# Another order of the merge products in the delta stage of a two-layer kernel

**Profiler page.** One profiled execution on the slowest core, in us unless ns is written; L12 is line 12 of the kernel. 1 busy time (PEld: TensorE's weight loads), 2 busy tenths in 40 slices (PEclk: granted clock), 3 DMA queues, 4 the chain that ended last, 5 costly groups with the idle time before them and its releaser, 6 DMA issues. The chain is left out here.

```text
span 1501.0 us, 30933 instructions
## 1 busy us (share of the span) xinstructions
PE 1394.7 (93%) x10224; PEld 1024.7 (68%) x10224; DVE 1092.6 (73%) x2693; ACT 795.3 (53%) x2335; POOL 751.6 (50%) x1035
## 2 busy tenths in 40 slices
PE   3679999999999999999999999998799889988996
PEld 2347787787877777778777787777655455556674
DVE  4579789897898978989789898896454556744445
ACT  0647757677586775867758677574311035521121
POOL 0536666756667567575675756754500022324132
PEclk9999999999999999999999999999999999997999
DMA  1220211202122021221221212201011092001413
GB/s 42 82 69 23 56 33 49 73 23 56 34 53 68 22 57 40 45 70 22 56 45 48 62 23 56 41 23 21 1 67 42 11 343 67 2 1 53 138 53 116
DMA packets 128652, 82.14 MB, mean 55 GB/s; under 512 B 92304, under 2 KB 110992, under 8 KB 128496
## 3 DMA queue, kind: packets, MB, share of 16 engines
q1 hardware_dynamic: 125152, 72.93, 17.9%
q0 software_dynamic: 2256, 6.18, 1.2%
q10 hardware_dynamic: 1088, 1.05, 0.2%
HBM read 62.38 MB, written 17.74 MB: 53 GB/s over the span
## 5 line engine op out<-in xcount | busy, mean ns | idle before, releaser
L903 DVE SCALAR_TENSOR_TENSOR dr_acc<-dr_pp,dr_wh,dr_acc 128x509 f32<-128x509 f32 (+2 forms) x384 | 277.7, 744 | 67.9 <-ACT dr_acc L763 61.9
L1122 PE MATMUL dr_pp<-xnT,dr_wh 128*128 128x512 f32 x512 | 240.5, 603 | 12.1 <-DMA dr_wh<-in_w_head 5.4
L718 POOL TENSOR_TENSOR dr_ds<-dr_dl,dr_hs 128x512 f32<-128x512 f32 x48 | 50.6, 1054 | 226.9 <-ACT dr_dl L866 226.9
L1122 PEld LDWEIGHTS dr_pp<-xnT,dr_wh 128*128 128x128 f32 x512 | 93.4, 192 | 95.5 <-issue 75.7
L763 ACT ACTIVATE dr_acc<-dr_pp,dr_wh 128x512 f32<-128x512 f32 x128 | 86.4, 691 | 104.8 <-PE dr_pp L1122 99.1
L1277 PE MATMUL dr_pp<-dr_wo,xn 128*128 128x256 f32 x512 | 123.0, 384 | 4.1 <-issue 4.1
L1154 PE MATMUL dr_pp<-dr_wh,xnT 128*128 128x256 f32 x512 | 119.0, 381 | 0.0
L1277 PEld LDWEIGHTS dr_pp<-dr_wo,xn 128*128 128x128 f32 x512 | 94.5, 192 | 21.7 <-issue 11.4
L1154 PEld LDWEIGHTS dr_pp<-dr_wh,xnT 128*128 128x128 f32 x512 | 95.5, 191 | 12.8 <-issue 1.0
L730 POOL TENSOR_TENSOR xn<-xn,dr_zs 128x512 f32<-128x512 f32 x64 | 81.6, 1274 | 43.9 <-DVE xn L1097 43.9
L874 ACT ACTIVATE xn<-xn 128x128 f32<-128x128 f32 x256 | 75.9, 305 | 39.7 <-DVE xn L1097 37.5
(11 more groups left out here) (291 smaller groups left out, 3606.1 us busy)
## 6 DMA issues: line engine op xcount, KB each, us to landing
dr_rows<-gt_rows SPq DMA_DIRECT2D x64, 256.0 KB, 3.8
dr_wh<-in_w_head SPq DMA_DIRECT2D x16, 776.0 KB, 5.9
ex_w<-in_moe SPq DMA_DIRECT2D x18, 608.0 KB, 13.0
dr_wo<-in_w_out SPq DMA_DIRECT2D x16, 256.0 KB, 2.8
dr_sorted_x<-ex_zero SPq DMA_DIRECT2D x1, 3999.0 KB, 30.0
so_xt<-dr_sorted_x SPq DMA_DIRECT2D x3, 1032.0 KB, 10.6
m_w<-in_moe SPq DMA_DIRECT2D x8, 384.0 KB, 3.1
dr_blocks_l<-dr_nl SPq DMA_DIRECT2D x128, 16.0 KB, 1.7
```

The source lines that it names most:

```text
L903: ins = dve.scalar_tensor_tensor(acc[q][:, back:], flat(ps)[:, 0:S - back], wh[at.ps][:, col:col + 1], acc[q][:, back:], ALU.mult, ALU.add)
L1122: mm = pe.matmul(flat(ps), wh[at.ps][:, w0:w0 + P], k.xnT[:, kt, b * S:(b + 1) * S], start=(kt == 0), stop=(kt == KT - 1))
```

**Timings so far.**

- time, median of 3: 1502.11 us
- profiled execution, its span: 1502.76 us, 1501.0 us
- TensorE (PE) busy: 1394.7 us, 93%
- VectorE (DVE) busy: 1092.6 us, 73%
- ScalarE (ACT) busy: 795.3 us, 53%
- GpSimd (POOL) busy: 751.6 us, 50%
- PE busy from 600 to 700 us, granted clock: 99.17 us, 1.00
- DVE, ACT busy from 600 to 700 us: 87.58 us, 72.98 us
- idle of PE ahead of the second products of levels 1 and 2 (L1202), until a transpose of `xb` (L1062) had ended: 3.3 us, 13 times, from 200 to 1000 us
- start of y0, y4, solve0, update0 in one head: 607.77, 615.91, 617.81, 621.23 us
- one transpose of `xa` or `xb`: 0.30 us
- `a0` or `a1` on DVE: 0.68 us

**Reference program.**

```python
def step(St, inp):
    q_t, k_t, v_t, g_t, b_t = inp
    St = St * jnp.exp(g_t)[..., None, None]
    v_old = jnp.einsum('bhk,bhkv->bhv', k_t, St)
    delta = (v_t - v_old) * b_t[..., None]
    St = St + k_t[..., None] * delta[:, :, None, :]
    o = jnp.einsum('bhk,bhkv->bhv', q_t, St)
    return (St, o)
...
mixed = jax.nn.silu(_causal_conv1d(hidden_states @ w_qkv, conv_w))
...
core = _gated_delta_rule(q, k, v, g, beta)
...
core = core * jax.lax.rsqrt(var + EPS) * norm_weight
core = core * jax.nn.silu(z)
return core.reshape(Bb, Ss, VDIM) @ w_out
```

**Patch.** Only the list ORDER changes: where the merge steps of the two halves stand in it. No operation, shape or buffer changes. On TensorE, merge products that stand next to each other with no other matmul between them make one stretch. Within a head the stretches of before are (v0 v1 y0), (v2), (y2), (v4 y1 y4), (v3), (y3), (v5), (y5); those of after are (v0 v1 y0), (y1 v2), (v3 y2), (y3 v4), (v5 y4), (y5).

```diff
--- before.py
+++ after.py
@@ -332,11 +332,12 @@
 ORDER = """
 tapa1+ conv0+ conv_r0+ tapb1+ am2++ conv3+ core_r3+++ tapc1+ conv2+ scaty++ tapa0+ silu1+ project3+++ tapb0+ gap2+
 conv_r3+ tapc0+ queries0+ silu0+ tapa3+ v0++ tapb3+ yz+ conv_r2+ v1++ tapa2+ dexp0+ y0++ project_r3+++ m0++
-qsq0+ conv5+ gap3+ tapc3+ v2++ dexp1+ tapb2+ keys1+ silu3+ tapc2+ ds0++ y2++ a0++ conv_r5+ xa0++ keys0+ scatx++ loadwo+++ m2++
-m1++ nscal+ gram0+ tapa5+ silu2+ v4++ tapb5+ a2++ y1++ xb0++ ds1++ keys_r1+ tapc5+ y4++ a1++ queries1+ keys_r0+ row2+
-mt0+ factor0++ v3++ m4++ at0+ solve0++ xa1++ ksq0+ tapa4+ conv4+ oz0++ a4++ tapb4+ y3++ qsq1+ st0++ update0++ row3+
-loadw++ o0++ m3++ corev0++ output0++ tapc4+ dl0++ mt1+ gram1+ rhs1++ ksq1+ recall1++ am3++ mt2+ gram2+ conv_r4+ nl0+ v5++
-dexp2+ nl1+ gath+ ds2++ nl2+ gram3+ dexp3+ mt3+ solve1++ a3++ at1+ recallq1++ oz1++ nl3+ dl1++ conv6+ xb1++ m5++
+m1++ qsq0+ conv5+ gap3+ tapc3+ y1++ v2++ dexp1+ tapb2+ keys1+ silu3+ tapc2+ ds0++ v3++ a0++ a1++ conv_r5+ xa0++ y2++ m2++
+keys0+ scatx++ loadwo+++ nscal+ gram0+ tapa5+ silu2+ m3++ xa1++ a2++ tapb5+ y3++ v4++ xb0++ ds1++ keys_r1+ tapc5+
+a3++ queries1+ m4++ v5++ y4++ keys_r0+ row2+ mt0+ factor0++ at0+ solve0++ ksq0+ tapa4+ conv4+ oz0++ a4++ tapb4+ qsq1+
+st0++ update0++ row3+
+loadw++ o0++ corev0++ output0++ tapc4+ dl0++ mt1+ gram1+ rhs1++ ksq1+ recall1++ am3++ mt2+ gram2+ conv_r4+ nl0+ 
+dexp2+ nl1+ gath+ ds2++ nl2+ gram3+ dexp3+ mt3+ solve1++ at1+ recallq1++ oz1++ nl3+ dl1++ conv6+ xb1++ m5++
 update1++ st1++ factor1++ row0 at2+ square0++ conv7+ tapa7+ silu4+ y5++ rhs2++ corev1++ recall2++ silu5+ o1++
 output1++ at3+ qs1++ tapb7+ core0++ factor2++ conv_r7+ row1 tapa6+ solve2++ tapc7+ conv_r6+ recallq2++ tapb6+ a5++
 oz2++ gate3+ lane0+ core_r0++ lane1+ update2++ tapc6+ dl2++ output2++ corev2++ lane2+ gathr+ qs2++ vals0+ lane3+
```

**Outcome.** The kernel now needs 5.8% more time.

The changed kernel takes 1586.72 us (median of 4 runs, 1582.79 to 1591.23) against 1502.87 us for the kernel before on the same chip. The ratio is 1.058, with a 95% interval of 1.0549 to 1.0612: the kernel is 84 us slower. The profiled execution took 1588.73 us, its span is 1587.0 us.

What follows compares the result with a forecast made beforehand. TensorE was taken to bound the delta stage. New waits of 2.6 us less 0.8 us saved gave 1.8 us a head, 28 us in sixteen; taking somewhat less, it forecast 1527 us, range 1507 to 1543 us.

Steps and rivals of the forecast that it cites:

- TensorE bounds the stage, so every wait counts: Delta stage: TensorE is busy 99.17 of 100 us, so a head costs what it issues plus each wait.
- y2 would wait about 0.5 us for the transposes behind a1: Ahead of y2: xa0 behind a1 on VectorE takes 2.2 us against 1.7 us of TensorE work, 0.5 us a head.
- 1.8 us of waiting ahead of v5 and solve0: Ahead of v5 and solve0: ScalarE's steps after y3 take 4.1 us, TensorE has 2.3 us of filler; 1.8 us a head.
- 0.3 us for the filler taken from behind solve0: Moving y3 and v5 removes filler from the chains through dl, ds and rhs: perhaps 0.3 us a head.
- 0.28 us saved for each stretch fewer, 9 us in all: Merge products on TensorE: each stretch fewer saves 0.28 us, two a head save 0.56 us, 9 us in all.
- the one ahead of y4 that is gone: Ahead of y4: the 0.25 us wait for the transposes of xb0 may go too, saving 4 us.
- The sum: Per head: 2.6 us of new waits less 0.8 us saved is 1.8 us, 28 us in sixteen heads.
- the prediction's way to 1489 us: ScalarE and VectorE, with slack, deliver the halves in time; only joined stretches and the lost wait count; faster: chance 0.09.

**Why the prediction was right in its direction and wrong in its size.**

The prediction was slower, 1527 us with a range of 1507 to 1543 us. The direction holds. The time, 1586.72 us, lies far outside the range: 84 us more in place of 25.

In the names of the steps, v and y are TensorE's two products of a merge, m and a the copies behind them, xa and xb VectorE's transposes; 0, 2 and 4 are the three levels of half 0, and 1, 3 and 5 those of half 1. conv5 is a product of the convolution on TensorE, tapa5, tapb5 and tapc5 are VectorE's multiply-adds that read its PSUM bank, queries1 and keys are transposing products of TensorE for a later head, and update0, recall1, solve1 and recall2 are the products that follow solve0.

**Main cause.** The new list puts the merge steps of half 1 among those of half 0, and each engine takes its steps in the listed order. solve0, on which the rest of the head hangs, needs half 0 alone. From y0 to solve0 a head now takes 14.61 us where it took 10.04 us, and TensorE waits in it four times: 0.44, 0.37, 2.09 and 0.87 us. At the full granted clock a head lasts 66.77 us in place of 62.34 us. The kernels between the two show how it builds up. With the first pair (y1 v2) alone a head lasts 63.74 us, with (v3 y2) too 64.43 us, with (y3 v4) too 66.32 us, and with (v5 y4) 66.77 us. The third step costs most, 1.89 us a head: it puts xa1, 1.25 us of transposes for half 1, on VectorE ahead of tapb5, xb0 and tapc5, in a row of 7.2 us without a pause. It also puts queries1, which needs the bank that tapc5 frees, ahead of y4; how the 1.89 us divide between the two is not shown.

**TensorE bounds the stage, so every wait counts.** Right. The waits of a head are the larger part of what was lost: over fourteen heads 62 of 80 us. With one wait of 2.06 us a head made on purpose in the kernel before (tapc5 moved behind at0), a head got 2.04 us longer.

**y2 would wait about 0.5 us for the transposes behind a1.** Right: v3 to y2 takes 1.05 us from start to start, 0.53 us more than without a wait.

**1.8 us of waiting ahead of v5 and solve0, since ScalarE's a3, m4, keys copy, sums of squares (ksq0) and a4 take 4.1 us and TensorE has 2.3 us of work.** This is the step that failed. It followed the chain through ScalarE alone and took TensorE's own work in that stretch as free to start. The chain that sets the time goes through VectorE and through a PSUM bank. queries1 cannot start until tapc5 has released the bank of conv5, and tapc5 stands behind a1, xa0, xa1 and xb0. The waits there are 2.17 us ahead of queries1 (start to start) and 0.88 us ahead of solve0, 3.05 us in place of 1.8. ScalarE itself stood idle for 0.99 us until y4 came, so its list was not the limit. With v5 and a3 put back alone, which shortens ScalarE's list, queries1 still waited 2.10 us and solve0 0.87 us. Nor is the bank alone to blame: with tapc5 moved ahead of xb0 its wait fell to 0.19 us, and a head gained only 0.95 us, because y4 then waited 0.73 us for xb0.

**A wait ahead of conv5.** The prediction has none, the same mistake in small: m1 now stands on VectorE ahead of tapc3, tapc3 frees the bank of conv5, and conv5 starts 0.51 us later.

**0.3 us for the filler taken from behind solve0.** Right in kind, too small. From start to start, 0.25 us are lost ahead of update0, 0.19 ahead of recall1, 0.41 ahead of solve1, 0.14 ahead of y5 and 0.23 ahead of recall2: 1.2 us.

**0.28 us saved for each stretch fewer, 9 us in all.** Right as far as the traces tell. The waits named here sum to 5.3 us; less 0.38 us, from start to start, for the one ahead of y4 that is gone, that is 4.9 us, and a head is longer by 4.43 us. That leaves about 0.5 us for two stretches, 0.25 us each (worked out, not measured; up to 0.4 us if the steps right behind a wait, which take up to 0.1 us longer, are counted with the waits). A kernel in which v3 alone is put behind y4 had solve0 0.12 us earlier, with 0.11 us lost to a wait of v3, and the same time within the runs' interval. The Trainium skill's page "TensorEngine Tiling (Array Packing)", in its section "Tiling Modes", says that changing the tiling mode drains the engine. The traces agree that there is a price: behind a product in 128*64 tiles another such product starts after 0.52 us and a matmul of the full array after 0.62 us, and behind a product of the convolution a full matmul starts after 1.72 us and one in tiles after 1.81 us.

**The sum.** The prediction had 1.8 us a head (sixteen times that is 29 us, not the 28 it says); measured are 4.43 us. Of the 2.6 us that it lacks, 1.25 us belong to the waits ahead of queries1 and solve0, 0.5 us to conv5, 0.9 us to the steps behind solve0.

**The clock.** Not in the prediction at all, which priced every row at the full granted clock. Over fourteen heads the kernel after is 80.3 us longer, of which 14 x 4.43 = 62 us are waits and 18 us go with stretches at the granted clock of 0.50 (1.2 to 3.6 us in each of eight heads). They follow the waits: with the first pair alone or the first two there are none between 110 and 1040 us, with one added wait of 2.06 us four, with waits of 2.09 and 0.87 us close together eight, with the last pair undone (waits of 2.10 and 0.87 us) eleven. The page "TensorE: Matmul & The Clock Gate" of the Trainium skill, in "Part 1: The HAM clock gate", says that the clock is gated by how busy TensorE has been. The trace agrees in that the fall to 0.50 at 665.2 us comes shortly after a stretch, from 662 to 664 us, in which TensorE was busy for 0.43 of 2 us. In the traces of all eight kernels the granted clock is either 0.50 or 1.00.

That the new chain would hide behind the slack of ScalarE and VectorE, the prediction's way to 1489 us, did not happen. Both engines have slack on average (VectorE is busy for 69% of the span), but VectorE has none between a1 and tapc5.

**What to carry to other kernels.**

When a list order is changed, follow the dependent chain of what is needed next on every engine it crosses, and follow each buffer that goes round (here four PSUM banks) to its last reader: that reader may stand behind steps that have nothing to do with it. A stretch of tiled products fewer was worth about a quarter of a microsecond here; work that covers a wait is worth the whole wait, and that is lost when the work is moved ahead (1.40 us a head for y1, a product of 0.98 us). Put steps of the other half only where the half that is needed first would wait anyway, as y1 did ahead of y4, and do not price an engine by its average slack.

**What was not expected of the hardware.**

- Waits of some 2 us cost more than they last. One of 2.06 us a head, in a kernel whose granted clock without it was 1.00 from 110 to 1040 us, brought it to 0.50 in four of the heads, and such a head lost 1.4 to 1.9 us more. Waits of 2.09 and 0.87 us, 1.7 us apart, did so eight times between 110 and 1040 us, at 1.2 to 3.6 us a head; the kernels with a wait of 1.14 us and smaller ones never did in that stretch.
- The same waits do not always bring it. In the changed kernel the heads with solve0 at 600.35 and at 667.88 us have the same waits to 0.01 us, and only the second ran it at the low clock. Why one and not the other stays open.
- Undoing the last pair made a head at full clock 0.45 us shorter and the kernel no faster, with eleven low-clock stretches against eight: the clock took back about 4 of some 6 us, more than half of what the order gained.
